# The last four token tiles of an attention and gate kernel: own x buffers, bias times gate on GpSimd, the last unit normalised by quarters

## The chip, the cores and the metric

One Trainium2 chip, eight cores, one launch. Every core runs the same program on its own share of the rows. The metric is the device time of the slowest core in microseconds, as the median of several executions. A core has TensorE (PE, matmuls), VectorE (DVE), ScalarE (ACT), GpSimd (POOL) and SyncE (SP); DMAs are started from the SP queue and from the POOL queue.

## The reference

The input x has shape 2 x 8192 x 1024 and is first normalised to xn. One branch is causal attention with 16 heads of 64; the other is a feed-forward network with ternary weights whose output becomes a gate:

```
xn = layernorm(x)
Q, K = rope(xn @ Wq + bq), rope(xn @ Wk + bk);  V = xn @ Wv + bv
s  = softmax(causal(Q K^T) / 8) V @ Wo + bo
h  = layernorm(gelu(xn @ ternary(W_fc)^T)) * ln_w + ln_b
g  = silu(h @ ternary(W_proj)^T)
y  = x + s * g
```

## The kernel before

A core owns every fourth row of one of the two sequences, 2048 rows, as 16 token tiles of 128 rows (tile t, with two column halves of 512; the index k is 2t + half). It works in stages. First come the projections of K and V for the whole sequence, then Q, then the first feed-forward matrix, whose result is parked in DRAM. The last stage, from about 883 us to the end, runs attention with everything else beside it.

Attention is cut into 32 units: a pair of heads q (0 to 7) and a group s of 512 own rows. UNITS puts the groups 1 and 0 first, then group 2 and last group 3, the token tiles 12 to 15. Within a unit the keys come in steps of 128; two steps make a period, 544 in all (NPER). TensorE computes scores into the banks psS, ScalarE takes the exponential into Pb (L942), VectorE masks the diagonal steps (L1275), and two periods later TensorE multiplies by V into the bank cv (L722) and sums the exponentials with a matrix of ones into the bank cs (L735). In a head's 64 partitions the sums stand in two blocks of 32 partitions, from even and from odd steps, and must be added across.

Between the two score steps of a period TensorE does a quota of side work (QUOTA, BLOCKS): blocks F are half a tile of the second feed-forward matrix (32 matmuls, L769), blocks W half a tile of the output projection with Wo (8 matmuls, one for each pair of heads, L751). They use the two banks side. The last six periods have no quota. Only the token tiles 0 to 11 have their W blocks inside attention.

When a unit's last sum is done, VectorE normalises it: unit_copy takes cv and cs out to cx and ua (L1164, L1165), unit_norm copies the sums across into ub in four blocks of 32 partitions (L1192), adds them (L1198), and then in four quarters of 128 rows takes reciprocals (L1175), multiplies (L1180) and adds the bias of V into Q_sb (L1186), 17 steps of the semaphore s_nr.

After the last unit, with nothing of attention left, TensorE first does the chunks 0 to 6 of the tiles 12, 13 and 14 into six banks (42 matmuls), waits for all four quarters of the last unit (`s_nr >= 17*32`), and then does the chunk 7 of those tiles and all of tile 15 (22 matmuls). VectorE then treats one tile after the other: out_read adds the output bias bob to the bank (L1247), out_mul multiplies by the gate gg (L1254), finish multiplies by 0.5 and adds x, which lies in the buffer xf (L1262). The buffer xf has two places, so the x of tile 14 can be loaded only after y of tile 12 has been stored from there. GpSimd issues these in its order:

```
for tc in range(11, 16):
    store_y(tc)
    if tc + 2 < 16:
        load_xf(tc + 2)
```

The gate of a half tile is made from the second feed-forward result by gate_read and gate_in on VectorE, tanh on ScalarE (L932) and gate_mul on VectorE (L1238); this goes on up to the last periods.

Of the kernel before, what the change touches and what calls it, by code (L numbers as in the profile page):

```python
# [14 lines left out]
D = 1024  # L15
# [71 lines left out]

QUOTA = [0] * J0 + deal(256, J0, J1) + deal(sum(SIZE) - 256, J1, J2) + [0] * (NPER - J2)
PER_OF = [j for j, m in enumerate(QUOTA) for _ in range(m)]
END = {}  # L90
done = 0
# [16 lines left out]
def build():  # L108
# [68 lines left out]
    def region(size, *groups):  # L177

        found = {}
        for i, group in enumerate(groups):  # L180
            e2 = ExitStack()
            for name, shape, dt in group:
# [18 lines left out]
                [("Kr", [128, NSLOT * 1024], BF16), ("Vr", [128, NSLOT * 1024], BF16), ("hw0", [128, OWN], BF16), ("hw1", [128, OWN], BF16),  # L201
                 ("ub", [128, 512], F32)])
    Wk_sb, Wv_sb, Kr, Vr, hw, ub = R2["Wk_sb"], R2["Wv_sb"], R2["Kr"], R2["Vr"], [R2["hw0"], R2["hw1"]], R2["ub"]
# [4 lines left out]
                 ("kr0", [128, 1024], BF16), ("kr1", [128, 1024], BF16), ("sq0", [128, 1024], BF16), ("sq1", [128, 1024], BF16)],  # L208
                [("Tp", [128, HCN * D], FP8), ("wpb0", [128, D], F32), ("wpb1", [128, D], F32), ("bob", [128, D], F32)])
    Wq_sb, tab, kab, pa, pbb = R3["Wq_sb"], [R3["tab0"], R3["tab1"]], [R3["kab0"], R3["kab1"]], R3["pa"], R3["pbb"]  # L210
    kr, sq = [R3["kr0"], R3["kr1"]], [R3["sq0"], R3["sq1"]]
    Tp, wpb, bob = R3["Tp"], [R3["wpb0"], R3["wpb1"]], R3["bob"]

    R4 = region(45 * 1024 - 512,
# [67 lines left out]
    s_stc = S("h_sums_copied")  # L282
    q_sd = S("q_h_sums_out")
    q_st = S("q_h_sums_by_token")
    s_sd = S("h_stats_dve")
# [73 lines left out]
    def sync_program(e):  # L359
# [87 lines left out]
        for i in range(NSLOT, len(LOADS)):  # L447
            load_kv(i)
        e.wait_ge(q_y[0], 16 * 8)
        e.wait_ge(q_y[1], 16 * 8)  # L450

    def gpsimd_program(e):
# [65 lines left out]
        load_xf(0)  # L518
        load_xf(1)
        for tc in range(2, 16):  # L520
            load_h(tc)
            if tc >= 5:
                store_y(tc - 5)
                load_xf(tc - 3)
        for tc in range(11, 16):
            store_y(tc)
            if tc + 2 < 16:
                load_xf(tc + 2)

    def tensor_program(e):  # L530
# [273 lines left out]

        e.wait_ge(s_gi, 32)
        e.wait_ge(s_fo, 24)
        e.wait_ge(s_ex, NSTEP)
        for tc in range(12, 15):
            for half in range(2):
                for _ in out_projection(tc, half, tail_banks[tc - 12][half], range(7)):  # L810
                    pass
        e.wait_ge(s_nr, 17 * 32)
        for tc in range(12, 16):
            for half in range(2):
                for _ in out_projection(tc, half, tail_banks[tc - 12][half], range(7, 8) if tc < 15 else range(8)):
                    pass

    def scalar_program(e):
# [102 lines left out]
        def token_rstd():  # L921
            e.wait_ge(s_sd, 4)
            e.activation(out=varc[:], in_=varc[:], func=AF.Ln, bias=epscol[:]).then_inc(s_sa, 1)
            e.wait_ge(s_sa, 1)
            e.activation(out=rstdc[:], in_=varc[:], func=AF.Exp, scale=-0.5).then_inc(s_sa, 1)

        def gate_tanh(k):
# [4 lines left out]
            e.activation(out=th[k % 2][:], in_=gg[k // 2 % 4][:, c], func=AF.Tanh, scale=0.5).then_inc(s_th, 1)  # L932

# [17 lines left out]
        for j in range(NPER, NPER + 8):  # L951
            if j in TANH_AT:
                gate_tanh(TANH_AT[j])

    def vector_program(e):
# [191 lines left out]
        def diagonal(i):  # L1147
            k = 2 * (i % 8) + i // 8
            if i == 0:
                e.wait_ge(s_sa, 2)  # L1150
            if i >= 2:
                e.wait_ge(s_cp, i - 1)
            e.tensor_scalar_mul(dg[i % 2][:], identb[:], colT[:, k:k + 1]).then_inc(s_dg, 1)

        def copy_columns(i):
            e.wait_ge(s_cp, 4 * (i + 1))
            d = (acc1, acc1, acc0, acc0)[i]
            e.tensor_copy(out=d[:, 512 * (i % 2):512 * (i % 2) + 512], in_=side[1][:]).then_inc(s_cc, 1)

# [96 lines left out]
        def finish(k):  # L1256
# [3 lines left out]
            if half == 0:  # L1260
                e.wait_ge(q_f[t % 2], 16 * (t // 2 + 1))
            e.scalar_tensor_tensor(out=x, in0=ob[half][:], scalar=0.5, in1=x, op0=ALU.mult, op1=ALU.add).then_inc(s_o, 1)  # L1262

# [18 lines left out]
        for j in range(NPER + 6):  # L1282
# [25 lines left out]
            if j in (10, 12, 14, 16):  # L1308
                copy_columns((j - 10) // 2)
        for t in range(12, 16):  # L1310
            for half in range(2):
                out_read(2 * t + half, tail_banks[t - 12][half])
            for half in range(2):
                out_mul(2 * t + half)
            for half in range(2):
                finish(2 * t + half)

# [93 lines left out]
```

## Time and profile before

| | us |
|---|---|
| median of three runs (2060.51, 2065.36, 2149.93) | 2065.36 |
| the profiled execution | 2063.44 |
| its span, first to last instruction of the slowest core | 2061.9 |
| spans of the eight cores | 2044.2 to 2061.9 |
| busy in the span: PE / ACT / DVE / POOL | 1922.2 / 1527.9 / 1043.6 / 120.3 |

The span lies 1.5 us under the time of its own execution. Busy shares are averages over stages with different limits; the change touches the last 40 us, so what counts there is the order of single instructions at the end.

### The profile page before, as it was taken

The numbers are of one execution on the slowest core, as the hardware profiler recorded it, in microseconds if no ns is written. First come the engines' busy times: TensorE is split into PE (matmuls) and PEld (weight loads), VectorE is DVE, ScalarE is ACT, GpSimd is POOL, SyncE is SP. The second block draws the span as 40 slices with busy tenths as digits, with TensorE's granted clock in tenths as the row PEclk, the third lists the DMA queues.
The fourth block names the chain that finished last, engine by engine and source line by source line (L and its number), as shares of the span: only waits on it lengthen the run. The fifth ranks groups of instructions, "written<-read, shape, count | busy, mean of one in ns | idle before, by whom it ended". The sixth has DMA issues, their size and how long they took to land.

```text
span 2061.9 us, 45607 instructions; the slowest of 8 cores (2044.2 to 2061.9 us)
## 1 busy us (share of the span) xinstructions
PE 1922.2 (93%) x16068; PEld 733.7 (36%) x16068; DVE 1043.6 (51%) x2068; ACT 1527.9 (74%) x1768; POOL 120.3 (6%) x178
## 2 busy tenths in 40 slices
PE   3999999999989999958999999999999999999995
PEld 1444444444433444423333333323332333232232
DVE  3565656657477888814666652443333332322225
ACT  1545555555524555566999999999999999999993
POOL 1101010110000000010000000000000000000000
PEclk8999999999999999978999999999999999999998
DMA  9898777776534666661434433433324433343221
GB/s 228 219 256 224 218 220 239 242 230 215 168 124 131 205 197 206 201 144 59 108 94 114 114 105 92 119 113 104 105 87 122 113 98 94 110 113 104 72 84 62
DMA packets 153635, 301.63 MB, mean 146 GB/s; under 512 B 16452, under 2 KB 69700, under 8 KB 150856
## 3 DMA queue, kind: packets, MB, share of 16 engines
q1 hardware_dynamic: 123208, 205.91, 34.2%
q0 software_dynamic: 30208, 92.81, 16.8%
q8 instruction: 137, 2.24, 0.5%
q14 instruction: 82, 0.67, 0.1%
HBM read 248.32 MB, written 58.74 MB: 149 GB/s over the span
## 4 chain that ended last, share of the span: by engine, by line
PE 60%; ACT 15%; DMA 9%; issue 7%; DVE 6%; ACTq 0%; DVEq 0%; POOL 0%; SPq 0%; POOLq 0%
ACT Pb L942 13%; PE psS L699 11%; PE pb L667 11%; PE pb L722 9%; PE pb L769 9%; DMA gt<-WfT 6%; PE pb L582 5%; PE psS L554 4%; PE pb L735 4%; PE pb L751 2%; DMA hcol<-h_dram 1%; DVE bst L965 1%; PE psS L570 1%; ACT kab L845 1%; DVE pa L991 1%
## 5 line engine op out<-in xcount | busy, mean ns | idle before, releaser
L942 ACT ACTIVATE Pb<-psS,bias 128x1024 bf16<-128x1024 f32 (+1 forms) x1056 | 1070.8, 1115 | 55.6 <-PE psS L701 53.4
L699 PE MATMUL psS<-Q_sb,Kr 64*128 64x512 bf16 (+11 forms) x1280 | 404.8, 344 | 32.8 <-ACT Pb L942 30.0
L701 PE MATMUL psS<-Q_sb,Kr 64*128 64x512 bf16 (+11 forms) x1280 | 407.9, 347 | 0.0
L722 PE MATMUL pb<-Pb,Vr 128*32 128x512 bf16 (+12 forms) x5120 | 328.3, 346 | 1.8 <-DVE ua L1165 1.7
L769 PE MATMUL pb<-Tp,hcol 128*128 128x512 fp8e4 x1024 | 301.9, 386 | 10.8 <-DMA hcol<-h_dram 10.8
L699 PEld LDWEIGHTS psS<-Q_sb,Kr 64*128 64x128 bf16 x1280 | 103.5, 93 | 450.9 <-issue 450.7
L582 PE MATMUL pb<-Wv_sb,xnT 128*128 128x512 bf16 x1024 | 235.2, 383 | 17.6 <-DMA Wv_sb<-Wv 17.6
L1275 DVE TENSOR_TENSOR Pb<-Pb,masks 128x128 bf16<-128x128 bf16 (+1 forms) x288 | 60.2, 215 | 354.7 <-ACT Pb L942 352.3
L554 PE MATMUL psS<-xnT,Wk_sb 128*128 128x512 bf16 x1024 | 231.4, 379 | 3.8 <-ACT kab L845 2.3
L667 PE MATMUL pb<-xoT,wft 128*128 128x512 bf16 x1024 | 226.3, 379 | 0.1
L735 PE MATMUL pb<-Pb,ones_b 128*32 128x512 bf16 (+13 forms) x2560 | 209.8, 341 | 0.0
L991 DVE TENSOR_TENSOR pa<-kab,tab 128x1024 bf16<-128x1024 bf16 x80 | 55.3, 692 | 208.0 <-ACT kab L845 200.1
L912 ACT ACTIVATE hb<-pb 128x512 bf16<-128x512 f32 x128 | 76.0, 595 | 113.7 <-PE pb L667 113.6
L855 ACT CAST Vst<-pb 128x512 bf16<-128x512 f32 x128 | 68.7, 589 | 112.3 <-PE pb L582 112.2
L582 PEld LDWEIGHTS pb<-Wv_sb,xnT 128*128 128x128 bf16 x1024 | 99.8, 99 | 134.3 <-issue 23.0
L554 PEld LDWEIGHTS psS<-xnT,Wk_sb 128*128 128x128 bf16 x1024 | 98.7, 98 | 118.0 <-issue 5.2
L667 PEld LDWEIGHTS pb<-xoT,wft 128*128 128x128 fp8e4 x1024 | 97.5, 97 | 114.2 <-issue 1.0
L722 PEld LDWEIGHTS pb<-Pb,Vr 128*32 128x32 bf16 x5120 | 87.5, 95 | 129.7 <-issue 116.5
L845 ACT ACTIVATE kab<-psS,bkc 128x512 bf16<-128x512 f32 x128 | 80.8, 682 | 69.2 <-PE psS L554 67.6
L1175 DVE RECIPROCAL ua<-ua 128x128 f32<-128x128 f32 x128 | 116.9, 934 | 3.3
L769 PEld LDWEIGHTS pb<-Tp,hcol 128*128 128x128 bf16 x1024 | 68.2, 98 | 129.6 <-issue 109.4
L701 PEld LDWEIGHTS psS<-Q_sb,Kr 64*128 64x128 bf16 x1280 | 102.6, 93 | 0.2 <-issue 0.2
(123 smaller groups left out, 1735.4 us busy)
## 6 DMA issues: line engine op xcount, KB each, us to landing
Kr<-K_dram SPq DMA_DIRECT2D x160, 256.0 KB, 3.0
Vr<-V_dram SPq DMA_DIRECT2D x160, 256.0 KB, 3.7
xt<-x_kv SPq DMA_DIRECT2D x64, 512.0 KB, 6.8
tab<-tabk SPq DMA_DIRECT2D x16, 1024.0 KB, 7.7
gt<-WfT POOLq DMA_DIRECT2D x32, 512.0 KB, 9.1
K_dram<-kr SPq DMA_DIRECT2D x64, 256.0 KB, 4.5
V_dram<-Vst SPq DMA_DIRECT2D x32, 512.0 KB, 7.8
gt<-WpT POOLq DMA_DIRECT2D x32, 512.0 KB, 6.8
```

The lines of the kernel that those rows point to most:

```text
L554: mm = e.matmul(bank, Wk_sb[:, c:c + 128], xnT[g % 2][:, fc * 512:(fc + 1) * 512], start=(fc == 0), stop=(fc == 7))
L582: mm = e.matmul(bank[:], xnT[g % 2][:, fc * 512 + sub * 128:fc * 512 + (sub + 1) * 128], Wv_sb[:, fc * D + 512 * half:fc * D + 512 * (half ...
L667: mm = e.matmul(pb[n % 2][:], wft[hc % 3][:, fc * 128:(fc + 1) * 128], xoT3[:, fc, 512 * tt:512 * (tt + 1)], start=(fc == 0), stop=(fc == 7))
L699: e.matmul(b[:, off:off + width], Kr[0:64, k0:k0 + 128], Q_sb[0:64, qc + q0:qc + q0 + width], start=True, stop=True, skip_group_check=True)
L701: mm = e.matmul(b[:, 512 + off:512 + off + width], Kr[64:128, k0:k0 + 128], Q_sb[64:128, qc + q0:qc + q0 + width], start=True, stop=True, ...
L722: e.matmul(cv[c:c + 32, q0:q0 + width], Vr[:, v0_ + c:v0_ + c + 32], P[:, 512 * h + off:512 * h + off + width], start=first, stop=last, ti ...
L735: mm = e.matmul(cs[c:c + 32, q0:q0 + width], ones_b[:, 0:32], P[:, 512 * h + off:512 * h + off + width], start=(i < 2 and p == 0), stop=(n ...
L769: mm = e.matmul(side[half][:], hcol[tc % 2][:, hc * 128:(hc + 1) * 128], Tp[:, hc * D + half * 512:hc * D + (half + 1) * 512], start=(hc = ...
L845: e.activation(out=kab[u % 2][:, 512 * ab:512 * (ab + 1)], in_=banks[ab], func=AF.Identity, bias=bias[:, 2 * p + ab:2 * p + ab + 1]).then_ ...
L912: e.activation(out=hb[hc % 2][:, 512 * tt:512 * (tt + 1)], in_=pb[n % 2][:], func=AF.Gelu).then_inc(s_gelu, 1)
L942: e.activation(out=Pb[n % NP][:].rearrange("p (h t) -> p h t", h=2)[:, :, 0:w], in_=psS[n % 2][:].rearrange("p (h t) -> p h t", h=2)[:, :, ...
L1175: e.reciprocal(out=ua[:, c], in_=ua[:, c]).then_inc(s_nr, 1)
```

## The change

- The last unit (31) leaves the tables COPY_AT and NORM_AT. After the last sum, VectorE and ScalarE each copy two of the four crossed 32-partition blocks of the sums straight from the bank into ub, ScalarE copies cv to cx, VectorE adds cs and ub into ua. VectorE then does the quarters 0 and 1, the outputs of tile 12, quarter 2, tile 13, quarter 3, tile 14, tile 15.
- TensorE does the chunks 0 to 6 of tile 12 (14 matmuls) as a quota of 3, 4, 4 and 3 in the last four periods. After the last sum it waits for quarter 0, does the two chunk 7 of tile 12, and then for each of the tiles 13, 14, 15 its 14 matmuls, a wait for the quarter of that tile, and two matmuls. Tile 15 uses the banks cv and cs.
- The x of the tiles 12 to 15 gets four buffers xl of its own, loaded on the POOL queue right after the first two xf, at the start of the stage. GpSimd multiplies bob by the gate (into bg) and adds it to xl for the eight half tiles as the gates become ready.
- For these tiles VectorE only multiplies the bank by the gate (two halves) and adds the second half to xl; GpSimd adds the first half. SP stores y by halves.
- The factor 0.5 of the gate moves into rstdc (one more small ScalarE instruction, at the end of token_rstd) and into acc0; tanh and finish lose their scale.

```diff
@@ tables
-COPY_AT = {ENDP[u] + 2: u for u in range(32)}
-NORM_AT = {ENDP[u] + 2 + k: (u, k) for u in range(32) for k in range(4)}
+COPY_AT = {ENDP[u] + 2: u for u in range(31)}
+NORM_AT = {ENDP[u] + 2 + k: (u, k) for u in range(31) for k in range(4)}
-QUOTA = ... + [0] * (NPER - J2)
+QUOTA += [0, 0, 3, 4, 4, 3]
@@ sync_program
+        for k in range(24, 32):
+            t, half = divmod(k, 2)
+            c = slice(512 * half, 512 * (half + 1))
+            if half:
+                e.wait_ge(s_o, 24 + t - 11)
+            else:
+                e.wait_ge(s_op, t - 11)
+            e.dma_start(out=y[t * 128:(t + 1) * 128, c], in_=xl[t - 12][:, c]).then_inc(q_yl, 16)
@@ gpsimd_program
+        e.wait_ge(s_pt, HCN)
+        for t in range(12, 16):
+            e.dma_start(out=xl[t - 12][:], in_=x_own[t * 128:(t + 1) * 128, :]).then_inc(q_xl, 16)
         for tc in range(2, 16):
             load_h(tc)
...
+        for k in range(24, 32):
+            e.wait_ge(s_gm, k + 1)
+            e.tensor_mul(bg[:], bob[:, c], gg[t % 4][:, c]).then_inc(s_bg, 1)
+            e.tensor_add(xl[t - 12][:, c], xl[t - 12][:, c], bg[:]).then_inc(s_xl, 1)
+        for t in range(12, 16):
+            e.wait_ge(s_fm, 2 * t + 1)
+            e.tensor_add(xl[t - 12][:, 0:512], xl[t - 12][:, 0:512], gg[t % 4][:, 0:512]).then_inc(s_op, 1)
@@ tensor_program, in side_work and after the periods
+            bank_free(len(BLOCKS) + 1)
+            for half in range(2):
+                yield from out_projection(12, half, side[half][:], range(7))
...
+        for tc in range(12, 16):
+            if tc == 15:
+                e.wait_ge(s_cl, 3)
+                e.wait_ge(s_nl, 3)
+            if tc > 12:
+                for half in range(2):
+                    for _ in out_projection(tc, half, tail_banks[tc - 12][half], range(7)):
+                        pass
+            e.wait_ge(s_nl, 3 * (tc - 12) + 6)
+            for half in range(2):
+                for _ in out_projection(tc, half, tail_banks[tc - 12][half], range(7, 8)):
                     pass
@@ scalar_program
+            e.activation(out=rstdc[:], in_=rstdc[:], func=AF.Copy, scale=0.5).then_inc(s_sa, 1)
...
+        e.wait_ge(s_pv, NSTEP)
+        for a in (0, 32):
+            e.copy(out=ub[a:a + 32, :], in_=cs[a ^ 32:(a ^ 32) + 32, :]).then_inc(s_cl, 1)
+        e.copy(out=cx[:], in_=cv[:]).then_inc(s_cl, 1)
@@ vector_program
+        for a in (64, 96):
+            e.tensor_copy(out=ub[a:a + 32, :], in_=cs[a ^ 32:(a ^ 32) + 32, :]).then_inc(s_nl, 1)
+        e.tensor_add(ua[:], cs[:], ub[:]).then_inc(s_nl, 1)
+        def last_quarter(i):
+            e.reciprocal(out=ua[:, c], in_=ua[:, c]).then_inc(s_nl, 1)
+            e.tensor_mul(cx[:, c], cx[:, c], ua[:, c]).then_inc(s_nl, 1)
+            e.tensor_scalar_add(Q_sb[:, qc:qc + 128], cx[:, c], bvc[:, 7:8]).then_inc(s_nl, 1)
+        def last_outputs(t):
+            for half in range(2):
+                e.tensor_mul(g, tail_banks[t - 12][half], g).then_inc(s_fm, 1)
+            e.tensor_add(xl[t - 12][:, 512:], xl[t - 12][:, 512:], gg[t % 4][:, 512:]).then_inc(s_o, 1)
+        last_quarter(0)
+        last_quarter(1)
+        for t in range(12, 16):
+            last_outputs(t)
+            if t < 14:
+                last_quarter(t - 10)
```

## Rows read from the trace of the kernel before

**Rows 1.** The spans of the cores, with the mean granted TensorE clock: the slowest.

```profile
core 0: 2061.9 us, clock 0.982
```

**Rows 2.** The chain that ended last, its end: start us, us, what.

```profile
2051.69 4.44 DMA xf<-x_own
...
2058.07 0.56 POOLq L1318
```

**Rows 3.** Timeline of TensorE: last periods, then the output projections after them.

```profile
2024.50 0.28 PE L699 MATMUL psS<-Q_sb,Kr 64*128 64x288 bf16 x1 [0.61 <-ACT Pb L942]
...
2025.59 0.28 PE L699 MATMUL psS<-Q_sb,Kr 64*128 64x256 bf16 x1
...
2027.49 0.29 PE L735 MATMUL pb<-Pb,ones_b 128*32 128x256 bf16 x2
2027.72 3.18 PE L751 MATMUL pb<-wo_sb,Q_sb 128*128 128x512 bf16 x14
...
2038.34 3.62 PE L751 MATMUL pb<-wo_sb,Q_sb 128*128 128x512 bf16 x16
```

**Rows 4.** Timeline of VectorE, from 2024 us: start, us, instruction, [idle before <-releaser].

```profile
2024.60 0.68 DVE L1238 SCALAR_TENSOR_TENSOR g<-th,g 128x512 f32<-128x512 f32 x1
...
2027.95 0.69 DVE L1164 COPY cx<-pb 128x512 f32<-128x512 f32 x1 [0.72 <-PE pb L735]
...
2029.35 1.77 DVE L1192 COPY ub<-ua 32x512 f32<-32x512 f32 x4
2031.22 0.69 DVE L1198 TENSOR_TENSOR ua<-ua,ub 128x512 f32<-128x512 f32 x1
...
2036.43 0.47 DVE L1186 TENSOR_SCALAR Q_sb<-cx,bvc 128x128 bf16<-128x128 f32 x2
2037.60 1.29 DVE L1247 TENSOR_TENSOR ob<-pb,bob 128x512 f32<-128x512 f32 x2 [0.70 <-PE pb L751]
...
2056.22 1.29 DVE L1262 SCALAR_TENSOR_TENSOR xf<-ob,xf 128x512 f32<-128x512 f32 x2 [2.47 <-DMA xf<-x_own]
```

**Rows 5.** Groups of ScalarE by shape: the copy out of a bank.

```profile
L855 ACT CAST Vst<-pb 128x512 bf16<-128x512 f32 x128 | 68.7, 589 | 112.3 <-PE pb L582 112.2
```

**Rows 6.** Groups of VectorE by shape, 890 to 2062 us: busy us, mean ns of one.

```profile
L1175 DVE RECIPROCAL ua<-ua 128x128 f32<-128x128 f32 x128 | 116.9, 934 | 3.3
...
L1186 DVE TENSOR_SCALAR Q_sb<-cx,bvc 128x128 bf16<-128x128 f32 x128 | 33.7, 291 | 0.3 <-DVE Q_sb L1186 0.3
L1180 DVE TENSOR_TENSOR cx<-cx,ua 128x128 f32<-128x128 f32 x128 | 31.5, 246 | 0.0
```

**Rows 7.** Timeline of TensorE: the first matmuls after another pause.

```profile
944.61 1.00 PE L685 MATMUL pb<-dg,ones_f 128*128 128x128 f32 x4 [4.55 <-DVE acc L1158]
```

**Rows 8.** Busy us of each engine by half microseconds; after POOL the granted clock, DMA share, GB/s.

```profile
944.50:945.00 0.50, 0.39 (x3) 0.42 (x4) 0.09 (x1) 0.00 (x0) 0.00 (x0) 0.82 0.00 0
...
948.00:948.50 0.50, 0.50 (x14) 0.17 (x6) 0.00 (x0) 0.50 (x1) 0.00 (x0) 0.77 0.00 0
...
2047.00:2047.50 0.50, 0.00 (x0) 0.00 (x0) 0.31 (x1) 0.00 (x0) 0.00 (x0) 0.82 0.47 66
```

**Rows 9.** Groups of GpSimd: its one computing instruction on large tiles.

```profile
L478 POOL COPY xoT<-xnT 128x1024 bf16<-128x1024 bf16 x16 | 16.7, 1042 | 93.0 <-ACT xnT L837 93.0
```

**Rows 10.** DMA issues, 885 to 2062 us: count, KB each, median us to landing.

```profile
Kr<-K_dram SPq DMA_DIRECT2D x155, 256.0 KB, 3.0
...
h_dram<-hw SPq DMA_DIRECT2D x1, 512.0 KB, 2.7
```

**Rows 11.** Timeline of TensorE, start of the stage: the wait for the first parked tile.

```profile
921.95 0.59 PE L769 MATMUL pb<-Tp,hcol 128*128 128x512 fp8e4 x1 [10.84 <-DMA hcol<-h_dram]
```

**Rows 12.** Landing of the two hcol loads issued at 894.3 and 896.0.

```profile
DMA to landing us min/median/max: 27.5/28.9/30.3
```

**Rows 13.** Landing of the two xf loads issued at 897.6 and 898.2.

```profile
DMA to landing us min/median/max: 29.9/30.2/30.6
```

**Rows 14.** Two microseconds of the same stretch; the last three numbers: clock, DMA share, GB/s.

```profile
927.00:929.00 2.00, 2.00 (x19) 0.49 (x20) 0.00 (x0) 0.44 (x1) 0.00 (x0) 0.50 0.12 47
```

More of the change, by code:

```diff
@@ L85, in deal @@
     return [total * b // run[-1] - total * a // run[-1] for a, b in zip(run, run[1:])]
-QUOTA = [0] * J0 + deal(256, J0, J1) + deal(sum(SIZE) - 256, J1, J2) + [0] * (NPER - J2)
+QUOTA = [0] * J0 + deal(256, J0, J1) + deal(sum(SIZE) - 256, J1, J2)
 PER_OF = [j for j, m in enumerate(QUOTA) for _ in range(m)]
+QUOTA += [0, 0, 3, 4, 4, 3]
 END = {}
@@ L212, in build @@
     Tp, wpb, bob = R3["Tp"], [R3["wpb0"], R3["wpb1"]], R3["bob"]
+    bg = R3["bg"]
+    xl = [R3["xl0"], R3["xl1"], R2["xl2"], R2["xl3"]]
     R4 = region(45 * 1024 - 512,
@@ L283, in build @@
     q_sd = S("q_h_sums_out")
+    q_xl = S("q_last_x")
+    s_bg = S("last_bias_times_gate")
+    s_xl = S("last_x_plus_bias")
+    s_nl = S("last_unit_steps")
+    s_cl = S("last_context_copied")
+    s_op = S("last_outputs_pool")
+    q_yl = S("q_last_y")
     q_st = S("q_h_sums_by_token")
@@ L448, in sync_program @@
             load_kv(i)
-        e.wait_ge(q_y[0], 16 * 8)
-        e.wait_ge(q_y[1], 16 * 8)
+        e.wait_ge(q_y[0], 16 * 6)
+        e.wait_ge(q_y[1], 16 * 6)
+        for k in range(24, 32):
[6 more added lines that the diff above has]
+            e.dma_start(out=y[t * 128:(t + 1) * 128, c], in_=xl[t - 12][:, c]).then_inc(q_yl, 16)
+        e.wait_ge(q_yl, 16 * 8)
     def gpsimd_program(e):
@@ L523, in gpsimd_program @@
                 store_y(tc - 5)
[L524 to L528, printed above, removed]
+                if tc - 3 < 12:
+                    load_xf(tc - 3)
+        store_y(11)
+        e.wait_ge(q_xl, 16 * 4)
+        e.wait_ge(q_bo, 16)
+        for k in range(24, 32):
+            t, half = divmod(k, 2)
+            c = slice(512 * half, 512 * (half + 1))
+            e.wait_ge(s_gm, k + 1)
+            if k > 24:
+                e.wait_ge(s_xl, k - 24)
+            e.tensor_mul(bg[:], bob[:, c], gg[t % 4][:, c]).then_inc(s_bg, 1)
+            e.wait_ge(s_bg, k - 23)
+            e.tensor_add(xl[t - 12][:, c], xl[t - 12][:, c], bg[:]).then_inc(s_xl, 1)
+        for t in range(12, 16):
+            e.wait_ge(s_fm, 2 * t + 1)
+            e.tensor_add(xl[t - 12][:, 0:512], xl[t - 12][:, 0:512], gg[t % 4][:, 0:512]).then_inc(s_op, 1)
     def tensor_program(e):
@@ L931, in gate_tanh @@
             c = slice(512 * (k % 2), 512 * (k % 2) + 512)
-            e.activation(out=th[k % 2][:], in_=gg[k // 2 % 4][:, c], func=AF.Tanh, scale=0.5).then_inc(s_th, 1)
+            e.activation(out=th[k % 2][:], in_=gg[k // 2 % 4][:, c], func=AF.Tanh).then_inc(s_th, 1)
         e.wait_ge(s_f, NF)
@@ L1149, in diagonal @@
             if i == 0:
-                e.wait_ge(s_sa, 2)
+                e.wait_ge(s_sa, 3)
             if i >= 2:
@@ L1157, in copy_columns @@
             d = (acc1, acc1, acc0, acc0)[i]
-            e.tensor_copy(out=d[:, 512 * (i % 2):512 * (i % 2) + 512], in_=side[1][:]).then_inc(s_cc, 1)
+            if i < 2:
+                e.tensor_copy(out=d[:, 512 * (i % 2):512 * (i % 2) + 512], in_=side[1][:]).then_inc(s_cc, 1)
+            else:
+                e.tensor_scalar_mul(d[:, 512 * (i % 2):512 * (i % 2) + 512], side[1][:], 0.5).then_inc(s_cc, 1)
         def unit_copy(u):
@@ L1261, in finish @@
                 e.wait_ge(q_f[t % 2], 16 * (t // 2 + 1))
-            e.scalar_tensor_tensor(out=x, in0=ob[half][:], scalar=0.5, in1=x, op0=ALU.mult, op1=ALU.add).then_inc(s_o, 1)
+            e.tensor_add(x, x, ob[half][:]).then_inc(s_o, 1)
         def mask(n):
```

39 lines of the change are left out of this document (22 added, 17 removed).

## The prediction

> **What bounds the kernel now.** I read the spans first: the slowest core has 2061.9 us [rows 1], and its execution took 2063.44, so 1.5 us lie outside the span. Then the chain that ended last, from its end backwards. Up to about 2028 it alternates between TensorE and ScalarE inside attention, where the change adds almost nothing. Its last part is a shuttle: a store of y, a load of x into the buffer that the store left, one addition on VectorE, the next store [rows 2]. In the timelines I took three marks. The last sum of attention starts at 2027.49 and takes 0.29, so attention ends at 2027.78 [rows 3]; call this T0. The last quarter of the last unit is in Q_sb at 2036.43 + 0.47 = 2036.90 [rows 4], T0 + 9.1. The last addition of x ends at 2056.22 + 1.29 = 2057.51 [rows 4], T0 + 29.7, and the span ends 4.4 us later, with the last store. The tail is thus 34.1 us, and no other core's work lies in it. Three costs stand in it: 9.1 us of normalising before TensorE may finish a tile, some 3.6 us of VectorE for each of four tiles (three pairs like the one of 1.29 us [rows 4]), and the waits for x, 2.47 us before the last tile [rows 4] and about as much before the one ahead of it.
>
> **The change part by part.** I rebuild the tail with its clock starting at a new T0, and first ask whether T0 moves.
>
> *Side work in the last four periods.* 14 matmuls are added there. Fourteen of the same kind took 3.18 us before [rows 3], less a fill of 0.17, so 0.215 each and 3.0 together. ScalarE sets the pace in these periods, and TensorE pauses for it: 0.61 us before the scores at 2024.50 [rows 3], which is a start-to-start room of some 0.7 to 0.8 us when the pipelined end is counted. Three or four matmuls (0.65 to 0.86) fit the periods nearly. Only in the last one, where the scores at 2025.59 follow without a pause [rows 3], the three matmuls push: 0.65 of delay, of which ScalarE still absorbs some, since those scores are wanted only after the exponential before. Behind them TensorE has no more pauses, so T0 moves by about 0.5 us, to 2028.3. Bounds: 0 (all absorbed) and 3.0 (nothing).
>
> *Crossing the sums.* Before: two copies out of the banks, four crossed copies (1.77), one addition [rows 4]. Now two crossed copies out of the bank on VectorE, two on ScalarE at the same time, then the addition. A 32-partition copy out of a bank is not in the trace. Its bounds are 0.44 (a quarter of 1.77) and 0.69 (the 128x512 copy out of a bank [rows 4]); I take 0.65, nearer the latter, as it reads the same bank over the same 512 columns. ScalarE's bank copy is 0.59 [rows 5], two of them 1.2. VectorE starts 0.17 after T0 as before and both are done at T0 + 1.5; the addition (0.69) ends at 2.25. ScalarE's third copy, of cv, is done by 1.95 and hidden.
>
> *Quarters.* One is a reciprocal, a multiplication and an addition that wait for each other: 0.934 + 0.246 + 0.291 [rows 6] and two gaps of 0.10 (that between the crossed copies, over at 2031.12, and the addition at 2031.22 [rows 4]), about 1.65. Quarter 0 is ready at T0 + 4.0 instead of T0 + 9.1, quarter 1 at 5.6.
>
> *TensorE.* It now has nothing to do from T0 until quarter 0: the 42 matmuls that filled this time are gone or stand behind the wait. Its first matmul comes at T0 + 4.15. Then 2 + 16 + 16 + 16 matmuls at 0.215 are 10.75 us. At full clock tile 13 is in its banks at 8.2, tile 14 at 11.7 and tile 15's first half at 14.9. But a pause of this length costs clock. After the pause of 4.55 us [rows 7] the granted clock fell from 2.4 to 1.2 GHz in the half microsecond in which matmuls resumed, and came back 3.5 us later [rows 8]; after this kernel's last matmul at 2038.34 + 3.62 = 2041.96 [rows 3] it fell at about 2047.2 [rows 8], 5.2 us on. The new pause of 4.2 us lies between. I take one stretch like that one [rows 7, 8]: 3.5 us at half rate, a loss of 1.7 us. Bounds: 0 (it does not fall), and 3.5 (two such stretches while work is there). So tile 13 is ready at 9.9, tile 14 at 13.4 and tile 15's first half at 16.6.
>
> *VectorE.* A tile now costs two multiplications from the bank and one addition: 0.60 + 0.69, a gap of 0.1, 0.69, or 2.05 against 3.6. Tile 12 runs from 5.6 to 7.65, quarter 2 to 9.25; tile 13 waits for its bank to 9.95 and ends at 12.0; quarter 3 to 13.6; tile 14 to 15.65; tile 15 waits for its bank, 16.65, and ends at 18.7. Without the clock loss VectorE and TensorE would be nearly even and the end 17.1; VectorE's own work alone gives 16.8.
>
> *GpSimd.* Sixteen operations on 128x512 f32 move there, and then four additions. Its one computing row is a copy, 1.04 us [rows 9]; VectorE's own addition of this form is 0.69 [rows 4]. Bounds 0.69 and 2.1 (twice the copy, for two inputs); I take 1.1. Seven of the eight pairs lie deep inside attention, where no engine waits for them. The last pair starts after the gate of 2024.60 + 0.68 [rows 4] and is over by 2027.6, long before tile 15. In the tail the first half's addition starts after the first multiplication and 1.1 us cover VectorE's second multiplication and addition (1.4), so it costs nothing; at 2.1 it would cost 0.8. GpSimd issues no DMA in the tail any more; the stores went to SP, whose queue is empty then.
> The Trainium skill (SBUF — State Buffer, the section on the two separate sides) says that GpSimd and a VectorE instruction with two SBUF inputs lock each other out of a shared pair of ports for a whole instruction. By it VectorE's addition of tile 15 could begin only when GpSimd's is over. The GPSIMD Engine Reference (section on performance versus the Vector engine) gives 4497 ns for such an addition of 2048 columns; a quarter of that is an estimate of 1.1 us. No row here has both engines at work on large tiles, so what the lock would make of the time is a rival below.
>
> *The four x buffers and the last store.* The two waits for x go (2.5 us and its like). x lands at the start of the stage. The last store is issued by SP 0.1 us after the addition, with up to 0.35 for the issue of the other half ahead of it, and lands in 2.7 to 3.0 us [rows 10]: 3.4 us against 4.4.
>
> *The early loads.* 2 MB more are queued behind xf(1) at about 899 us. The DMA engines are full there: TensorE waits 10.84 us for the first parked tile, to 921.95 [rows 11]. Loads of this queue landed in the order of their issue: hcol at 894.3 + 27.5 = 921.8 and 896.0 + 30.3 = 926.3 [rows 12], xf up to 898.2 + 29.9 = 928.1 [rows 13]. New ones land behind them, from 928 on, where the engines were nearly idle (share 0.12 [rows 14]), until 937 (at 4.5 us for 1 MB, the distance of the two hcol landings [rows 12], 2 MB take 9 us). Cost nothing; if the order does not hold it is the rival on the other side.
>
> *The rest.* One more ScalarE instruction on 128x16 and the moved factors cost at most 0.3 us, once.
>
> Sum: new end of the tail 18.7 + 3.4 = 22.1 after T0 = 2028.3, so 2050.4 against 2061.9: 11.5 us less, or 11 with the small item. From the execution's own 2063.44 that is 2052.4; the median of the runs shown is 1.9 higher, 2054.4. I say 2053, between the two.
>
> **The rivals.** *A: the clock holds.* Then the end is 17.1, with it 1.6 us less: 2051 to 2052 on the scale above. For it: the clock stood for 5.2 us after the last matmul. Against it: the pause of 4.55 us lost it. *B: GpSimd and VectorE take turns, or GpSimd is slow.* VectorE's additions are held up in each tile by GpSimd's, 0.4 us or more for each of three tiles (partly hidden where VectorE waits for TensorE), and the last by 0.5 to 1.5, and the last masks of attention by up to 1.1 us when they meet the last pair. Together 2 to 3: 2055.5. *C: two stretches at low clock, and T0 moves by 2 to 3 us*, so 1.8 + 2: 2057. *D, slower than before: the early loads share the engines instead of queueing.* If all transfers in flight at 899 to 928 advance evenly, hcol(0) lands with the last of them, near 928 + 9 = 937 instead of 921.8, and TensorE with all of attention behind it stands 15 us longer. The point from which this decides is a delay of hcol(0) of 11 us; the full case gives 2053 + 15 = 2068. Against it: the landings in order of issue [rows 12, 13]. *E: the order does not hold what it says*, say the waits for x return as waits for gates or stores; against it, every gate is done at 2025.3 [rows 4]. That would leave half the gain: 2059.
>
> **How the numbers follow.** The forecast 0.48, A 0.17, B 0.15, C 0.11, D 0.05, E 0.04. The fast executions shown differ among themselves by 5 us (2060.5 to 2065.4), and this goes on every case. Low: A at the lower edge of that scatter with a T0 that does not move, 2047. High: C and E with the scatter, 2063. D lies outside. The whole gain is 0.5% of the time; 2%, about what a measurement of this kernel can tell from no change, is 41 us, more than the whole tail. Faster by over 2% would need more than is there: 0.01; slower by over 2% needs an accident of 41 us in the early loads or the order of waits: 0.02.
>
> **What the profile after would show.** The last sum near T0 + 0.5 against before; quarter 0 four microseconds after it; TensorE idle until then and the granted clock at 0.50 for about 3.5 us from then on, with its 16 matmuls of tile 13 taking over 5 us; tile 15's bank, not x, as what VectorE waits for last; GpSimd's addition near 1.1 us and VectorE's last addition after it or not (B); hcol still landing near 27.5 us after issue (D); and 3 to 3.5 us from the last addition to the end. I am wrong if the tail from the last sum to the end is not 20 to 24 us, or if attention itself has become longer.

## The result, and the profile after

The changed kernel takes 2054.19 us (median of six runs, 2048.31 to 2209.97), the one before 2061.99 (six runs, 2060.45 to 2149.93). In some executions, whatever the kernel, cores of one die show a lower granted clock and end later (2149.93 and 2209.97 here); the ratios, medians and means of spans from here on leave them out, the means also three milder ones (2076.36, 2083.90 and 2084.18). The ratio is 0.9953, with an interval of 0.9935 to 0.9972: some 10 us faster (6 to 13), or half a per cent, and so within the 2% of "no change". The forecast was 2053.0. The profiled execution took 2055.19 with a span of 2053.5 on its slowest core; that is core 3 now, where it was core 0 before [rows 1].

In the profiled executions the cores of both programs end 17 to 18 us apart, and it is not the same core that is last in every execution. So beside the time I read two figures that scatter less: the distance from one mark in the last diagonal of attention (TensorE's scores of 480 columns) to the end of the core's span, and the mean of the eight spans. Before, the distance is 44.13 us (mean of the cores; 43.8 to 44.6); after, it is 33.73 (33.1 to 34.1), 10.4 less. The mean of the spans fell by 8.8 us, from 2053.0 (18 executions) to 2044.2 (8), both on the chip of experiment 10. The gain lies where the change was made. Whether the 1.6 us between the two figures are lost elsewhere or are scatter, the means can't tell: those of the eight single executions of the kernel after reach from 2040.3 to 2047.8.

The timeline of TensorE after, core 3, the rows that answer to [rows 3]:

```profile
2019.35 0.36 PE L736 MATMUL psS<-Q_sb,Kr 64*128 64x480 bf16 x1 [0.51 <-ACT Pb L985]
...
2028.13 0.28 PE L736 MATMUL psS<-Q_sb,Kr 64*128 64x256 bf16 x1
...
2029.94 0.29 PE L772 MATMUL pb<-Pb,ones_b 128*32 128x256 bf16 x2
2034.74 1.01 PE L788 MATMUL pb<-wo_sb,Q_sb 128*128 128x512 bf16 x2 [4.52 <-DVE Q_sb L1378]
2035.55 9.41 PE L788 MATMUL psS<-wo_sb,Q_sb 128*128 128x512 bf16 x32
2044.80 3.62 PE L788 MATMUL pb<-wo_sb,Q_sb 128*128 128x512 bf16 x16
```

The last sum ends at 2030.23, the new T0. From the mark it is 10.87 to 10.91 us over the eight cores, against 9.83 before: attention ends 1.05 us later. Then TensorE stands 4.52 us, where it had matmuls before. Its 32 matmuls for the tiles 13 and 14 take 9.41 us; the 16 of tile 15, at full clock, take 3.62.

VectorE after, core 3, from the last mask on; it answers to [rows 4]:

```profile
2029.36 0.32 DVE L1326 TENSOR_TENSOR Pb<-Pb,masks 128x64 bf16<-128x64 bf16 x1 [1.07 <-ACT Pb L985]
2030.40 1.42 DVE L1364 COPY ub<-pb 32x512 f32<-32x512 f32 x2 [0.72 <-PE pb L772]
2031.99 0.69 DVE L1367 TENSOR_TENSOR ua<-pb,ub 128x512 f32<-128x512 f32 x1 [0.17 <-DVE ub L1364]
2032.85 0.95 DVE L1374 RECIPROCAL ua<-ua 128x128 f32<-128x128 f32 x1 [0.17 <-DVE ua L1367]
...
2034.31 0.29 DVE L1378 TENSOR_SCALAR Q_sb<-cx,bvc 128x128 bf16<-128x128 f32 x1
...
2036.16 1.28 DVE L1387 TENSOR_TENSOR g<-pb,g 128x512 f32<-128x512 f32 x2
2037.55 1.26 DVE L1389 TENSOR_TENSOR xl<-xl,g 128x512 f32<-128x512 f32 x1
...
2041.47 1.29 DVE L1387 TENSOR_TENSOR g<-psS,g 128x512 f32<-128x512 f32 x2 [1.01 <-PE psS L788]
...
2048.37 1.29 DVE L1387 TENSOR_TENSOR g<-pb,g 128x512 f32<-128x512 f32 x2
2049.77 1.25 DVE L1389 TENSOR_TENSOR xl<-xl,g 128x512 f32<-128x512 f32 x1
```

Quarter 0 is in Q_sb at 2034.60, T0 + 4.4. VectorE waits once for a bank, 1.01 us for tile 13 (0 to 1.01 over the cores). Before tile 15's multiplications at 2048.37 it shows no idle time, but that bank comes only just in time: TensorE's last matmul ends at 2048.42. Its last addition ends at 2051.02, T0 + 20.8. Each addition of 512 columns takes 1.26 us where this form took 0.69 [rows 4]. Beside them stand GpSimd's rows and the one of SP:

```profile
2026.88 1.33 POOL L560 TENSOR_TENSOR bg<-bob,g 128x512 f32<-128x512 f32 x1 [26.34 <-DVE g L1289]
2028.36 1.28 POOL L562 TENSOR_TENSOR xl<-xl,bg 128x512 f32<-128x512 f32 x1
2036.99 1.27 POOL L565 TENSOR_TENSOR xl<-xl,g 128x512 f32<-128x512 f32 x1 [7.36 <-DVE g L1387]
...
2049.21 1.26 POOL L565 TENSOR_TENSOR xl<-xl,g 128x512 f32<-128x512 f32 x1 [1.43 <-DVE g L1387]
```

```profile
2038.33 13.09 SPq L471 DMA_DIRECT2D y<-xl  x8
```

GpSimd's first addition of the tail ends at 2036.99 + 1.27 = 2038.26. VectorE's, at 2037.55, ends at 2038.81, 0.55 behind that: a part of its own length. This fits an addition that is recorded from its start and does its work only after the other's; experiments 1, 3 and 6 put it to the test. The last store lands 2.5 us after VectorE's last addition.

The clock, in half microseconds of core 3; after POOL stand the granted clock, the DMA share and GB/s, as in [rows 8]:

```profile
2033.00:2033.50 0.50, 0.00 (x0) 0.00 (x0) 0.50 (x1) 0.00 (x0) 0.00 (x0) 0.95 0.00 0
2033.50:2034.00 0.50, 0.00 (x0) 0.00 (x0) 0.40 (x2) 0.00 (x0) 0.00 (x0) 0.50 0.00 0
...
2040.00:2040.50 0.50, 0.50 (x4) 0.14 (x2) 0.35 (x2) 0.00 (x0) 0.00 (x0) 0.73 1.01 381
2040.50:2041.00 0.50, 0.50 (x4) 0.26 (x3) 0.00 (x0) 0.00 (x0) 0.00 (x0) 1.00 0.10 33
```

It fell from 2.4 to 1.2 GHz at about 2033.45, 3.2 us after the last matmul had ended and while TensorE still stood, and came back at about 2040.27, 6.8 us later. It fell in every core, but not alike: in six cores 2.0 to 3.2 us after the last sum, within the pause, and then for 6.8 us; in the cores 0 and 4 after 4.5 and 4.9 us, as the matmuls resumed, and then for 3.4.

The start of the stage, the first parked tile (answers to [rows 11]) and its loads (to [rows 12]); the four new loads of x were issued at 899.05:

```profile
922.45 0.58 PE L806 MATMUL pb<-Tp,hcol 128*128 128x512 fp8e4 x1 [9.71 <-DMA hcol<-h_dram]
```

```profile
DMA to landing us min/median/max: 27.7/29.2/30.7
```

### The profile page after: what moved, and what is told of

Its sections match the earlier page's. It is cut to its first block, busy times and chain, and to the rows that moved or that the text cites. A ratio compares the mean times of both kernels' runs of the same rounds, so it can differ in the third digit from the quotient of the medians.

```text
span 2053.5 us, 45635 instructions; the slowest of 8 cores (2036.7 to 2053.5 us)
## 1 busy us (share of the span) xinstructions
PE 1929.2 (94%) x16068; PEld 735.9 (36%) x16068; DVE 1045.0 (51%) x2052; ACT 1529.5 (74%) x1772; POOL 143.6 (7%) x194
## 4 chain that ended last, share of the span: by engine, by line
PE 63%; ACT 14%; DMA 9%; issue 7%; DVE 7%; ACTq 0%; DVEq 0%; POOL 0%; SPq 0%; POOLq 0%
PE psS L736 12%; ACT Pb L985 11%; PE pb L704 11%; PE pb L759 10%; PE pb L806 9%; DMA gt<-WfT 6%; PE pb L619 6%; PE psS L591 4%; PE pb L772 4%; PE pb L788 2%; DMA hcol<-h_dram 1%; DVE bst L1013 1%; PE psS L607 1%; ACT kab L886 1%; PE psS L576 1%
## 5 line engine op out<-in xcount | busy, mean ns | idle before, releaser
L619 PE MATMUL pb<-Wv_sb,xnT 128*128 128x512 bf16 x1024 | 236.8, 385 | 16.6 <-DMA Wv_sb<-Wv 16.6
```

What stands on the lines that cost most here:

```text
L619: mm = e.matmul(bank[:], xnT[g % 2][:, fc * 512 + sub * 128:fc * 512 + (sub + 1) * 128], Wv_sb[:, fc * D + 512 * half:fc * D + 512 * (half ...
```

## The experiments

After the result two theories stood against each other on what makes the tail as long as it is and T0 late. In one, the low clock makes VectorE wait for banks, and the side work moves T0. In the other, VectorE and GpSimd take turns, and this sets VectorE's chain. L numbers in the rows are those of each kernel.

**1. No side work in the last periods.** Tile 12's matmuls go behind the last sum, where the pause is.

```diff
-QUOTA += [0, 0, 3, 4, 4, 3]
+QUOTA += [0] * 6
 # tensor_program, after the last sum: the 14 matmuls of tile 12, then the wait for quarter 0
```

> The kernel after, with the 14 matmuls of tile 12 taken out of the last four periods and put behind the last sum, ahead of the wait for quarter 0. Measured from the last unit's scores of 480 columns to the end of the span (before 43.9 us, after 34.1 us) and from the last sum (tail: before 34.1, after 23.3). Theory: the 14 matmuls push the last sum by 1.05 us, and the pause of 4.5 us on TensorE costs clock for which VectorE waits 1.0 us before tile 13. Then the scores-to-sum distance goes back from 10.9 to 9.8 us, the pause shrinks to about 1.3 us, the granted clock stays at 1.00, VectorE no longer waits for tile 13, and 34.1 becomes about 32.1. Rival: TensorE's work is what counts in the tail; three microseconds of matmuls more behind the sum then lengthen the tail to about 26 and 34.1 becomes about 36.

One execution, 2054.26 us. The pause is filled but for 1.2 us, behind T0 the clock holds until TensorE's work is done, and VectorE's last addition ends at T0 + 19.55 in every core, where it was 19.7 to 20.8. The tail from T0 to the end is 22.1 to 22.4 us instead of 22.2 to 23.3. That part came as expected. The other did not: T0 stays 10.87 behind the mark (one core 11.09) though not one side matmul stands before it. VectorE and GpSimd of core 0:

```profile
2020.37 1.81 DVE L1324 TENSOR_TENSOR Pb<-Pb,masks 128x128 bf16<-128x128 bf16 x2 [0.78 <-ACT Pb L983]
```

```profile
2019.40 1.33 POOL L560 TENSOR_TENSOR bg<-bob,g 128x512 f32<-128x512 f32 x1 [26.34 <-DVE g L1287]
2020.87 1.26 POOL L562 TENSOR_TENSOR xl<-xl,bg 128x512 f32<-128x512 f32 x1
```

```profile
2022.33 0.29 PE L759 MATMUL pb<-Pb,Vr 128*32 128x256 bf16 x4 [0.75 <-DVE Pb L1324]
```

The last two masks, some 0.2 us of work each, end at 2022.18, just after GpSimd's last pair at 2022.13, and TensorE stands 0.75 us for them. So the pair that is over "long before tile 15" is dear on the other side: it meets the last masks.

**2. Tile 13 in the pause, side work kept.** 14 matmuls of tile 13 move ahead of the wait for quarter 0.

```diff
+        chunks_of(13, range(7))      # 2 x 7 matmuls, before the wait for quarter 0
         for tc in range(12, 16):
-            if tc > 12:
+            if tc > 13:
```

> The kernel after, with only the order of TensorE changed: the 14 matmuls of tile 13 come ahead of the wait for quarter 0 and fill the pause. The periods of attention are as after. Theory of the clock: TensorE is idle for 1.4 us instead of 4.5, the clock stays at 1.00, tile 13 is in its bank before VectorE asks for it, and the tail goes from 23.3 to about 22.3 us, VectorE being the bound from then on. Rival: the clock falls all the same, or VectorE's own chain sets the end already, and the tail stays at 23.3.

One execution, 2052.3 us. The tail is 22.1 us in every core and VectorE waits for no bank. The clock did not stay up as expected: in five of the eight cores it fell at some 6 us behind T0, for 3.4 us, without cost, since TensorE was ahead. VectorE's chain ends at T0 + 19.55 again. Experiments 1 and 2 agree: in the kernel after, the low clock costs the end of that chain 0.2 us in the two cores with the short stretch and 0.6 to 1.2 in the others, no more.

**3. GpSimd adds nothing in the tail.** VectorE adds whole tiles.

```diff
-            e.tensor_add(xl[t - 12][:, 512:], xl[t - 12][:, 512:], gg[t % 4][:, 512:]).then_inc(s_o, 1)
+            e.tensor_add(xl[t - 12][:], xl[t - 12][:], gg[t % 4][:]).then_inc(s_o, 1)
 # and the four additions of GpSimd are gone; both stores of a tile wait for s_o
```

> The kernel after, with GpSimd's four additions in the tail removed: VectorE adds a whole tile (1024 columns) in one instruction, and SP stores both halves after it. Theory of the turns: VectorE's half addition takes 1.26 us after only because GpSimd's addition, running beside it, keeps it waiting; alone a whole-tile addition costs about 1.22 us, so the tail stays within 0.3 us of 23.3 and GpSimd's help is worth nothing. Rival: the 1.26 us have another reason and GpSimd does relieve VectorE; then four additions cost 0.5 us more each and the tail is about 25.4.

One execution, 2048.12 us, but the distance from the mark is 34.16, 0.4 more than after. In VectorE of core 1 an addition of twice the columns costs as much as half of it did beside GpSimd:

```profile
2031.30 1.23 DVE L1383 TENSOR_TENSOR xl<-xl,g 128x1024 f32<-128x1024 f32 x1
```

VectorE's last addition ends at T0 + 19.5 to 20.8, where it is 19.7 to 20.8 in the kernel after, and only the last store comes later, 3.05 us behind it instead of 2.5, since both halves are issued then. GpSimd's help is worth the 0.5 us of the earlier half store and nothing on VectorE. That the engines take turns is shown by this and the 1.81 of experiment 1, which goes when the pair is moved (experiment 6). This execution was the shortest of all the profiled ones, while its tails are among the longest of the kernels with the new tail: so little does one time say here.

**4. The kernel before with the four x buffers alone.**

```diff
-            src = xf[tc % 2]
+            src = xf[tc % 2] if tc < 12 else xl[tc - 12]
 # x of tiles 12 to 15 loaded to xl at the start of the stage, as in the change; all else as before
```

> The kernel before, with only the four own x buffers, loaded at the start of the stage, for the tiles 12 to 15; normalising, additions, and stores as before. Theory: the two waits for x (2.75 and 2.47 us) go and nothing takes their place, so the tail is 34.1 - 5.2 = 28.9 us and the time about 5 us less, ratio 0.9975; the other half of the gain is the normalising and the output steps. Rival one: the loads disturb the start of the stage and give the gain back (TensorE's wait for the first parked tile over 14 us). Rival two: the waits turn into waits for the stores, tail over 32.

Median of nine 2057.85 against 2060.83 (seven) on the same chip; the ratio is 0.9998 (0.9962 to 1.0033), too wide for a quarter of a per cent either way. The tails decide: 28.5 to 28.7 us against 34.0 to 34.7 before (expected 28.9), and the distance from the mark fell by 5.4 us. The mean of the spans was 2047.6 in eight executions against 2052.6 in seven of before on this chip. Half of the whole gain is the two waits for x. VectorE of core 6 has no wait from tile 12 to its end at T0 + 24.3.

**5. The x loads ahead of the parked tiles.** The case of the slower rival, made on purpose.

```diff
+        e.wait_ge(s_pt, HCN)
+        for t in range(12, 16): e.dma_start(out=xl[t - 12][:], ...)
         load_h(0)
         ...
         load_xf(1)
-        e.wait_ge(s_pt, HCN)
-        for t in range(12, 16): e.dma_start(out=xl[t - 12][:], ...)
```

> The kernel after, with the four loads of the own x buffers moved ahead of the two hcol loads on the POOL queue at the start of the stage (the tail is as after). Theory: the queue works in the order of issue, so behind hcol and xf the loads cost nothing, and ahead of them their 2 MB put the landing of hcol(0) off by about 9 us: it lands 34 to 38 us after its issue plus the issue time instead of 27.7, TensorE waits about 19 us for it instead of 9.7, and every core's span grows by 8 to 9 us (mean of the eight about 2055 instead of 2046). Rival, equal sharing of the engines by all transfers in flight: the place in the queue does not matter, hcol(0) lands as late or early as after and the spans stay.

One execution, 2059.38 us; the mean of the spans is 2049.9, 4.1 below that of before on this chip (2054.0, eight executions), where the kernel after is 8.8 below (on another chip). The distance from the mark is that of after (33.7), so what is lost is lost at the start of the stage. TensorE waits 13.1 to 21.2 us for the first parked tile, where it waits 3.1 to 11.4 after and 6.6 to 12.4 before. Core 3, TensorE's wait and the landing of hcol:

```profile
926.29 0.59 PE L806 MATMUL pb<-Tp,hcol 128*128 128x512 fp8e4 x1 [17.08 <-DMA hcol<-h_dram]
```

```profile
DMA to landing us min/median/max: 31.6/33.1/34.6
```

What stands ahead in this queue delays hcol, what stands behind it does not (27.7 after, 27.5 before [rows 12]). The loads land in the order of issue. The size was off: 34 to 38 us to landing, a wait of 19 and spans longer by 8 to 9 were expected. In core 3 hcol was also issued 2.0 us later behind the load of Wo, so it landed 5.9 us later in all, and the mean of the spans is longer by 4 to 5. Why 2 MB ahead cost less than the 9 us forecast stays open.

**6. As 1, and GpSimd's last pair after the last sum.**

```diff
             e.wait_ge(s_gm, k + 1)
+            if k == 31:
+                e.wait_ge(s_pv, NSTEP)
```

> The kernel after, without the side quota of the last four periods (as in the first experiment) and with GpSimd's last pair of bias times gate held back until the last sum is done. In the first experiment the scores-to-sum distance stayed at 10.87 us, and VectorE's last mask took 1.8 us with the mask before it instead of 0.4. New theory: GpSimd's last pair, which runs just there, keeps the last mask waiting (both instructions read two SBUF operands); held back, the mask runs at once and the distance is 9.83 us as before. Rival: something else in the changed kernel moves the last sum, and it stays at 10.87. The tail behind the sum should be 22.1 us in either case.

T0 is 9.83 behind the mark in all cores, exactly that of before, and the tail 22.0 to 22.1; the distance is 31.90. One execution, 2054.41 us; its mean of the spans was 2041.2. The last mask of core 4 is short again, and GpSimd's pair starts behind the sum:

```profile
2029.94 0.19 DVE L1326 TENSOR_TENSOR Pb<-Pb,masks 128x64 bf16<-128x64 bf16 x1 [0.35 <-ACT Pb L985]
```

```profile
2030.88 1.27 POOL L562 TENSOR_TENSOR bg<-bob,g 128x512 f32<-128x512 f32 x1 [28.86 <-PE pb L774]
```

**7. The kernel after with the late pair alone** (the same two lines).

> The kernel after, with only GpSimd's last pair held back until the last sum is done; the side quota stays. If the side work of 14 matmuls moves the last sum by itself (my sum of the prediction, 0.5 us; TensorE's timeline after, 1.0), the distance scores to sum stays at 10.7 to 10.9 us although the mask is free. If only GpSimd's pair moved it, it goes back to 9.83.

T0 is 10.75 behind the mark (one core 10.82). So the 14 side matmuls alone move it by 0.92 us, the pair alone by 1.04 (experiment 1), both together by 1.05. Each covers the other, and taking out one of them shows almost nothing: in the kernel after, the pair on top of the side work costs 0.1 us.

**8. A tail built on this.** On top of 6: the quarters multiply straight from the bank cv (ScalarE's copy of it goes), GpSimd adds both halves of the tiles 12 to 14 behind VectorE's multiplications, and tile 15 uses the banks side.

```diff
-            e.tensor_mul(cx[:, c], cx[:, c], ua[:, c]).then_inc(s_nl, 1)
+            e.tensor_mul(cx[:, c], cv[:, c], ua[:, c]).then_inc(s_nl, 1)
...
         for t in range(12, 16):
+            for half in range(2 if t < 15 else 1):
+                e.wait_ge(s_fm, 2 * t + half + 1)
+                e.tensor_add(xl[t - 12][:, c], xl[t - 12][:, c], gg[t % 4][:, c]).then_inc(s_op, 1)
```

> A version made of what the runs showed: no side quota, TensorE fills the pause with tile 12's 14 matmuls, GpSimd's last pair comes after the last sum, the quarters multiply straight from the bank cv (one SBUF operand), GpSimd adds both halves of the tiles 12, 13 and 14 while VectorE goes on, and only tile 15 is shared; tile 15 uses the side banks again. Theory of the turns: VectorE's multiplications then never meet GpSimd, TensorE becomes the bound with tile 15 in its bank at about 15.1 us after the last sum, and the tail is about 20.3 us, from scores of 480 columns to the end 30.1 us against 33.1 to 34.1 after and 44 before; time about 3.5 us under after, ratio to before about 0.994. Rival: GpSimd's six additions and its last pair still hold VectorE up, and the tail stays near 22 us.

Median of seven 2050.4; ratio to before 0.9916 (0.9883 to 0.9950), while the medians (2050.4 and 2063.9) give 0.9935. The distance from the mark is 31.09 (expected 30.1), the tail 20.7 to 21.5 (20.3), VectorE's chain ends at T0 + 18.1. VectorE of core 3, first the same three steps while GpSimd is idle and then while it adds (its rows below), then the end:

```profile
2024.01 0.29 DVE L1376 TENSOR_TENSOR cx<-pb,ua 128x128 f32<-128x128 f32 x1
2024.41 0.29 DVE L1378 TENSOR_SCALAR Q_sb<-cx,bvc 128x128 bf16<-128x128 f32 x1
...
2025.86 0.94 DVE L1374 RECIPROCAL ua<-ua 128x128 f32<-128x128 f32 x1
2026.90 0.29 DVE L1376 TENSOR_TENSOR cx<-pb,ua 128x128 f32<-128x128 f32 x1
2027.30 0.82 DVE L1378 TENSOR_SCALAR Q_sb<-cx,bvc 128x128 bf16<-128x128 f32 x1
...
2034.17 1.29 DVE L1387 TENSOR_TENSOR g<-pb,g 128x512 f32<-128x512 f32 x2 [1.46 <-PE pb L793]
```

```profile
2025.55 2.49 POOL L570 TENSOR_TENSOR xl<-xl,g 128x512 f32<-128x512 f32 x2 [3.92 <-DVE g L1387]
```

The reciprocal (0.94) and a multiplication with an operand in a bank (0.29) run at full speed beside GpSimd. The addition of the bias, from SBUF to SBUF, takes 0.82 instead of 0.29 and ends at 2028.12, behind GpSimd's 2028.04. I had held it for free. And VectorE now waits 1.46 us for tile 15.

**9. As 8, with seven matmuls of tile 13 in the pause.**

```diff
         chunks_of(12, (0, 1), range(7))
+        chunks_of(13, (0,), range(7))
```

> The best version so far with one more edit: seven matmuls of tile 13 (one half) also go ahead of TensorE's wait for quarter 0. In that version TensorE still stands idle for 1.3 us before quarter 0 and ends at 15.4 us after the last sum, and VectorE waits 1.5 us for it. Theory: TensorE is the bound of that tail, so filling the pause brings its end to 14.1 to 14.3 us, VectorE's wait to about 0.3, and the tail from 20.7 to 19.5 us. Rival: VectorE or GpSimd is the bound all the same (GpSimd's seven additions of 1.27 us follow each other without a gap), and the tail stays at 20.7.

Median of eight 2052.5, ratio 0.9942 (0.9915 to 0.9969). VectorE's wait is gone and its chain ends at T0 + 16.6, but the tail is 20.75 to 20.9 (expected 19.5), hardly shorter than in 8. The rival had it right: GpSimd, one addition behind another, ends at 2048.16, T0 + 17.7, and the last store follows it. Core 0, VectorE's addition of tile 15 and GpSimd's last three:

```profile
2045.79 1.25 DVE L1396 TENSOR_TENSOR xl<-xl,g 128x512 f32<-128x512 f32 x1
```

```profile
2044.01 4.15 POOL L570 TENSOR_TENSOR xl<-xl,g 128x512 f32<-128x512 f32 x3 [0.89 <-DVE g L1392]
```

Here the turn goes the other way as well. Two of GpSimd's additions take 2.49, as in 8, and the third, at 2046.46, takes 1.71 instead of 1.26 and ends behind VectorE's, which is over at 2047.04.

**10. The kernel after again, on the chip of 9.**

> The kernel after, unchanged, timed on the same chip and beside the same runs of before as the improved version. Its tail is 22.2 to 23.3 us behind a last sum that comes 10.87 us after the scores of 480 columns. Theory: the time follows the sum of both, so it lies 3.5 to 4.5 us over the improved version and 9 to 11 us under before (ratio 0.995 to 0.996). Rival: the scatter of the eight cores' spans, some 5 us, hides the difference between the two.

Median of eight 2054.7, of before 2063.0 (19); ratio 0.9951 (0.9925 to 0.9976), as at first. The distance from the mark is 33.69. The mean of the spans is 2044.2 against 2041.3 for experiment 9 and 2053.0 for before; the 2.9 us between 10 and 9 (3.5 to 4.5 were expected) are the difference of their distances, 33.69 - 30.77. Experiment 8, on another chip, has 2040.2 against 2054.0 for before, 13.8 less, and 13.0 less by its distance. By this measure 8 and 9 beat both kernels. Their ratios (0.9916, 0.9942) overlap with that of the kernel after (0.9951), so by the time of the slowest core the step from after to them is not settled.

## Why the prediction was right, and where it was wrong

The median came out 1.2 us above the forecast and the gain came from where it was forecast (10.4 us of distance for a forecast of 11); but the middle of the chain was not as forecast, and its misses cancel in part.

*T0.* Forecast +0.5 for the side work, within bounds of 0 and 3.0; measured +1.05. The side work alone is 0.92 (experiment 7), so this term was too small by nearly half. What the sum put at nothing, GpSimd's last pair, is by itself as large (experiment 1), though it adds only 0.1 beside the side work. The step looked at tile 15 alone ("over by 2027.6, long before tile 15"), while the last masks of attention run on VectorE at that moment. Rival B had named this. "No engine waits for them" held for the other pairs, though VectorE did not go free: in core 3 six of them met the normalising of a unit, and its four crossed copies took 5.38 us instead of 1.77 [rows 4]. From the same scores of 480 columns one unit earlier to the mark it is 59.3 us in both kernels.

```profile
1974.18 5.38 DVE L1243 COPY ub<-ua 32x512 f32<-32x512 f32 x4
```

*Crossing and quarters.* Crossed copies done at T0 + 1.6 (forecast 1.5), addition 2.45 (2.25), quarter 0 at 4.4 (4.0), quarter 1 at 6.0 (5.6). A 32-partition copy out of a bank takes 0.69, the upper bound, not 0.65, and the two of VectorE 1.42 with the gap between them. The steps of 1.65 held.

*The clock.* The mechanism was right, rival A fell: the pause of 4.5 us loses the clock in every core. The size was off. I took one stretch of 3.5 us at the lower level; the cores 0 and 4 had it, the six others 6.8, rival C's two stretches. In core 3, 5.5 of them had work in them, which is 2.75 us lost. Tile 13's banks were ready at T0 + 11.2 instead of 9.9. It cost less than this, at most 1.2 us at the end (experiments 1 and 2), because VectorE was late as well. The 5.2 us "for" rival A were one core: over the eight cores of the kernel before, the clock fell 2.0 to 5.3 us after the last matmul.

*VectorE.* This is the step that failed: 2.05 for a tile and a chain of 16.8 us. (The prediction's own terms add up to 2.08 for a tile and, with 2.05, to 17.0 for the chain.) Without waits the chain is 19.55 us (experiments 1 and 2), 2.55 more than 17.0. Four additions of 1.26 instead of 0.69 are 2.3 of this; the rest is mostly the crossing. That is rival B's mechanism and nearly its price (2 to 3 us together). The Trainium skill (SBUF — State Buffer, SBUF: two separate sides) says that the two engines' shared pair of ports is an exclusive lock, which whichever instruction starts first holds to its end. The trace agrees, with 0.55 us from GpSimd's end to VectorE's. The forecast and B were set as alternatives; they hold together, each with a smaller effect than alone. Tile 15's bank was thus not what VectorE waits for last, if by little: it shows no idle time there, and its own chain ends the tail.

*GpSimd's operation.* Forecast 1.1 between 0.69 and 2.1; measured 1.26 to 1.27 for the addition. "Costs nothing" held for the order (its half was always stored first) and failed for the additions of VectorE beside it.

*The x waits.* Both gone, as forecast (5.4 us of distance in experiment 4, forecast 2.5 and about as much).

*The last store.* 2.5 us against 3.4 forecast: GpSimd's half was ready 0.55 us before VectorE's, so its issue no longer stood ahead, and the store landed 2.2 us after its issue instead of 2.7 to 3.0. This paid for part of what VectorE lost.

*The early loads.* As forecast: hcol 27.7 us after issue (27.5 before), xl behind xf. Rival D is refuted by the trace, and experiment 5 shows that the order matters, at about two thirds of the 9 us that the prediction gave 2 MB. Rival E has nothing for it. Of rival C, the longer low clock occurred in six of the eight cores, the shift of T0 by 2 to 3 did not.

Sum on core 3: T0 0.55 later than forecast, the last addition 2.1 later (20.8 against 18.7), the store 0.9 earlier: 1.7 us, within the scatter of a single execution. That the total came out close is in part luck. It owes something to the store, which gave back part of what VectorE lost, to the middle value chosen between 2052.4 and 2054.4, and to the scatter: the median of before that was shown, 2065.36, is 2061.99 with three more runs, and by these medians the gain is 7.8 us. One of the prediction's own signs of being wrong, that "attention itself has become longer", came in small: 1.05 us, of which it had allowed 0.5.

## What to carry to other kernels

When work is handed to GpSimd, list what VectorE runs at that moment and where its operands lie. Here additions, multiplications and masks with two operands in SBUF waited their turn, so half an addition handed over saved nothing, while steps with an operand in a bank ran on. When two suspects can hide each other, one experiment that removes a single one proves neither guilty nor free; remove both, then put each back alone. If a change is worth half a per cent on the slowest of eight cores, read it on each core from a mark near the change: by the time of the slowest core, a dozen runs of each did not separate the kernel after from those of the experiments 8 and 9.

## What the runs showed of the hardware

- The clock does not fall only in long pauses. In 6 of the 48 tails without side work beside the last diagonals (one execution of eight cores each of before and of the experiments 1, 4, 6, 8 and 9) it fell during these diagonals, with the last sum 11.08 us behind the mark instead of 9.83; in none of the 48 with that side work (after, and experiments 2, 3, 5, 7, 10). The side work costs some 0.9 us in every core; the fall, where it comes, costs 1.25 (0.2 in experiment 1, where the pair delays T0 anyway). In experiment 4, core 6, no idle time of TensorE over 0.61 us stands before the fall, and TensorE was busy in most of the low stretch:

```profile
2022.50:2023.00 0.50, 0.12 (x4) 0.00 (x0) 0.00 (x0) 0.50 (x2) 0.00 (x0) 1.00 0.00 0
2023.00:2023.50 0.50, 0.27 (x4) 0.14 (x4) 0.32 (x2) 0.50 (x2) 0.00 (x0) 0.93 0.00 0
2023.50:2024.00 0.50, 0.50 (x12) 0.17 (x12) 0.50 (x1) 0.50 (x2) 0.00 (x0) 0.50 0.00 0
...
2026.50:2027.00 0.50, 0.50 (x20) 0.40 (x16) 0.05 (x1) 0.00 (x0) 0.00 (x0) 0.66 0.00 0
```

- A wait for the other engine's turn is no idle time in the profile: the VectorE row is simply longer (1.26 for 0.69, 0.82 for 0.29, 1.81 for two masks of some 0.2). Only the duration of the same form elsewhere gives it away. It works both ways: GpSimd's third addition in experiment 9 took 1.71 for 1.26.
- Beside GpSimd a reciprocal (0.94) and a multiplication with one operand in a bank (0.29) kept their time in experiment 8. The bias addition (0.82 for 0.29) and the crossed copies from SBUF to SBUF (5.38 for 1.77) did not, though each reads one tile only. Whether they are held for the same reason as the additions with two tiles is open. The Trainium skill (SBUF — State Buffer, SBUF: two separate sides) says that the lock is also taken by VectorE's faster modes that use two ports; whether these instructions run in one, no run here shows.
- A copy of 32 partitions by 512 columns out of a bank takes 0.69 us on VectorE, as one of 128 partitions does (0.69 [rows 4]), and 0.58 on ScalarE, where one of 128 took 0.59 [rows 5].
